# Five message-passing layers on one core: the vector engine's constants moved to a PSUM bank, a unit's fetch and clearing moved to the scalar engine, and one bank instead of two for the window sums

## The diff under test

- `IOTA` (its first 96 columns), the column `PIOTA`, and the rows `CROW` and `GROW` get copies in a PSUM bank `CONST`; `one_hot`, `shift` and the product of pass 2 read them there. `CROW` exists only there.
- `hot_T` becomes a scalar_tensor_tensor, `(DROW - FIRST) == PIOTA`, with `PIOTA` broadcast out of PSUM, instead of a tensor_scalar from SBUF.
- `PAG` has one bank in place of two, and TensorE's sum of a super-chunk now waits until the sum before it has been added to `AGG`.
- `fetch` (the copies to `Z`, `IU`, `XU`, and the clearing in `AGG`) goes from the vector engine to the scalar engine, as Copy activations.
- In pass 0 the exponential goes to the PSUM bank `NA` instead of in place in `NEG`, and the vector engine reads it there.
- The gathers stay as they were: written out, filled chunks alone. Waits move with the work.

```diff
-        PAG = [pb("PAG0", [P, 512]), pb("PAG1", [P, 512])]
+        PAG = pb("PAG", [P, 512])
+        CONST = pb("CONST", [P, 512])
+        IOTA_P = CONST[:, 0:WIN]
+        PIOTA_P = CONST[:, WIN:WIN + 1]
+        CROW_P = CONST[:, P:P + H]
+        GROW_P = CONST[:, 2 * P:2 * P + H]
...
# scalar engine
+            def copy(dst, src_):
+                return nc.scalar.activation(dst, src_, ACT.Copy)
+            def fetch(p, u, m):
+                copy(Z[0:m, :], AGG[0:m, bass.ds(u * UNIT, UNIT)])
+                if p in (2, 3):
+                    copy(IU[0:HALF, :], INV[0:HALF, bass.ds(u * 2, 2)])
+                last = copy(XU[0:HALF, :, :] if p else XU[0:HALF, :, 0:D],
+                            X[0:HALF, bass.ds(u * 2, 2), :] if p else X[0:HALF, bass.ds(u * 2, 2), 0:D])
+                last.then_inc(staged[p], 1)
+                act.wait_ge(staged[p], u + 1)
+                act.sem_inc(act_go, 1)
+                copy(AGG[:, bass.ds(u * UNIT, UNIT)], ZERO[:, :]).then_inc(cleared[p], 1)
...
-                    nc.scalar.activation(NEG[:, :], NEG[:, :], ACT.Exp).then_inc(l0_exp, 1)
+                    act.wait_ge(l0_pos, u + 1)
+                    nc.scalar.activation(NA[:, 0:2 * UNIT], NEG[:, :], ACT.Exp).then_inc(l0_exp, 1)
...
+                        if h == 0:
+                            act.wait_ge(added, i * SLOTS + (SUPERS * p + 2))
+                            act.sem_inc(act_go, 1)
                         stage_of_turn(act, turn_units, node[p], h)
...
# vector engine
-                return nc.vector.tensor_tensor(OH[:, b, :, :], IOTA[:, 0:WIN].unsqueeze(1).to_broadcast([P, GROUP, WIN]),
+                return nc.vector.tensor_tensor(OH[:, b, :, :], IOTA_P.unsqueeze(1).to_broadcast([P, GROUP, WIN]),
                                                d.unsqueeze(2).to_broadcast([P, GROUP, WIN]), ALU.is_equal)
...
-                return nc.vector.tensor_tensor(dst, dst, PAG[b][0:m, 0:WIN], ALU.add)
+                return nc.vector.tensor_tensor(dst, dst, PAG[0:m, 0:WIN], ALU.add)
...
-                nc.vector.tensor_scalar(MIXT[0:WIN, b, :], DROW[:, b, :], FIRSTP[0:WIN, bass.ds(t, 1)], None,
-                                        ALU.is_equal).then_inc(hotT_ready, 1)
+                nc.vector.scalar_tensor_tensor(MIXT[0:WIN, b, :], DROW[:, b, :], FIRST[0:WIN, bass.ds(t, 1)],
+                                               PIOTA_P[0:WIN, :].to_broadcast([WIN, SUPER]),
+                                               ALU.subtract, ALU.is_equal).then_inc(hotT_ready, 1)
...
-                nc.vector.tensor_tensor(rows_, rows_, CROW[:, :].unsqueeze(1).to_broadcast([P, GROUP, H]), ALU.add)\
+                nc.vector.tensor_tensor(rows_, rows_, CROW_P.unsqueeze(1).to_broadcast([P, GROUP, H]), ALU.add)\
                   .then_inc(bn_shifted, 1)
...
# TensorE
-                    last = mm(PAG[h % 2][0:m, 0:WIN], msg[:, j, 0:m], OH[:, h % 2, j, :], j == 0, j == GROUP - 1)
+                    last = mm(PAG[0:m, 0:WIN], msg[:, j, 0:m], OH[:, h % 2, j, :], j == 0, j == GROUP - 1)
...
-                pe.wait_ge(added, i * SLOTS + (SUPERS * p + h + 1))
+                pe.wait_ge(added, i * SLOTS + (SUPERS * p + h + 2))
```

More of the change, by code:

```diff
@@ L55 @@
 RMAX = bass.bass_isa.ReduceOp.max
-SPANS_READY, ROWS_READY, PREP_READY, TABLES_READY = 5, 31, 33, 35
+SPANS_READY, ROWS_READY, PREP_READY, TABLES_READY = 5, 33, 35, 38
 ROWS_OUT = 4 * 16
@@ L176, in gnn_kernel @@
         BC = sb("BC", [P, 3])
-        CROW = sb("CROW", [P, H])
         GROW = sb("GROW", [P, H])
@@ L420, in node0 @@
             def node0(u, stage):
+                if stage == 0:
+                    fetch(0, u, D + 1)
                 if stage == 1:
@@ L440, in node1 @@
             def node1(u, stage):
+                if stage == 0:
+                    fetch(1, u, H)
                 if stage == 1:
@@ L452, in node2 @@
             def node2(u, stage):
+                if stage == 0:
+                    fetch(2, u, D)
                 if stage == 1:
@@ L470, in node3 @@
                 if stage == 0:
+                    fetch(3, u, H)
                     nc.scalar.activation(HB, HT[:, bass.ds(u * UNIT, UNIT)], ACT.Relu,
@@ L497, in node4 @@
             def node4(u, stage):
+                if stage == 0:
+                    fetch(4, u, D)
                 if stage == 2:
@@ L519, in _ @@
             act.sem_inc(act_go, 1)
+            act.wait_ge(x_loaded, 16)
             for p in range(LAYERS):
+                if p and p != 3:
+                    act.wait_ge(x_kept[p - 1], UNITS)
                 if p == 2:
@@ L534, in _ @@
                             nc.scalar.activation(G[:, h, :, :], G[:, h, :, :], ACT.Relu).then_inc(bn_relu, 1)
+                        if h == 0:
+                            act.wait_ge(added, i * SLOTS + (SUPERS * p + 2))
+                            act.sem_inc(act_go, 1)
                         stage_of_turn(act, turn_units, node[p], h)
                 left = first_left(act)
+                act.wait_ge(added, SUPERS * (p + 1) + 2)
                 units(act, left, UNITS, node[p])
@@ L568, in _ @@
             link(nc.vector.tensor_scalar(IDENT[:, :], IOTA[:, :], PIOTA[:, 0:1], None, ALU.is_equal))
+            link(nc.vector.tensor_copy(IOTA_P, IOTA[:, 0:WIN]))
+            link(nc.vector.tensor_copy(PIOTA_P, PIOTA[:, :]))
             dve.wait_ge(spans_out, 1)
@@ L624, in _ @@
             dve.wait_ge(loaded, ALL_LOADED)
+            link(nc.vector.tensor_copy(GROW_P, GROW[:, :]))
             link(nc.vector.tensor_scalar(DI, SRC[:, :], float(R), None, ALU.mult))
@@ L640, in far_link, with add_window, add_super @@
                 dve.sem_inc(dve_go, 1)
-            def add_window(b, m, at):
+            def add_window(m, at):
                 dst = AGG[0:m, bass.ds(at, WIN)]
-                return nc.vector.tensor_tensor(dst, dst, PAG[b][0:m, 0:WIN], ALU.add)
-            def add_super(p, s, h, m):
-                b = h % 2
+                return nc.vector.tensor_tensor(dst, dst, PAG[0:m, 0:WIN], ALU.add)
+            def add_super(p, s, m):
                 w0 = dve.value_load(FIRST_I[0:1, bass.ds(s, 1)], min_val=0, max_val=N)
@@ L652, in add_super @@
                 dve.wait_ge(added, s + (SUPERS * p + 2))
-                add_window(b, m, w0).then_inc(added, 1)
+                add_window(m, w0).then_inc(added, 1)
             def far_super(p, s, h, m):
@@ L667, in far_super @@
                         dve.wait_ge(far_summed, dve.snap(far))
-                        far_link(add_window(b, m, within(w0 + it * WIN)))
+                        far_link(add_window(m, within(w0 + it * WIN)))
                     one_hot(b, targets(s)).then_inc(far_hot, 1)
@@ L710, in steps_of @@
                 return run, done
[L712 to L722, removed]
             def layer_norm(p, u, run, n=1, k=0):
@@ L757, in node0 @@
             def node0(u, stage):
-                if stage == 0:
-                    dve.wait_ge(x_loaded, 16)
-                    fetch(0, u, D + 1)
                 if stage == 1:
@@ L775, in node0 @@
                     dve.wait_ge(l0_exp, u + 1)
-                    nc.vector.scalar_tensor_tensor(NEG[:, :], NEG[:, :], -1.0, POS[:, :], ALU.add, ALU.add)\
+                    nc.vector.scalar_tensor_tensor(NEG[:, :], NA[:, 0:2 * UNIT], -1.0, POS[:, :], ALU.add, ALU.add)\
                       .then_inc(l0_elu, 1)
@@ L787, in node1 @@
             def node1(u, stage):
-                if stage == 0:
-                    fetch(1, u, H)
                 if stage == 3:
@@ L798, in node2 @@
             def node2(u, stage):
-                if stage == 0:
-                    fetch(2, u, D)
                 if stage == 2:
@@ L813, in node2 @@
                     nc.vector.tensor_tensor(GH[0:HALF, :, :], Y2[0:HALF, :, :],
-                                            GROW[0:HALF, :].unsqueeze(1).to_broadcast([HALF, 2, H]), ALU.mult)\
+                                            GROW_P[0:HALF, :].unsqueeze(1).to_broadcast([HALF, 2, H]), ALU.mult)\
                       .then_inc(h_ready, 1)
@@ L823, in batch_norm @@
             def batch_norm():
-                dve.wait_ge(l2_stats, UNITS)
+                dve.wait_ge(l2_stats, UNITS + 1)
                 nc.vector.bn_aggr(BMV[:, :], BST[:, :, :].rearrange("p u c -> p (u c)")).then_inc(bn_step, 1)
@@ L847, in batch_norm @@
                 dve.wait_ge(bn_rows, 1)
-                move(CROW[:, :], NA[:, 0:H]).then_inc(bn_step, 1)
+                move(CROW_P, NA[:, 0:H]).then_inc(bn_step, 1)
                 dve.wait_ge(bn_step, 9)
@@ L863, in add_normed @@
                                                          XU[0:HALF, a_, 0:D], ALU.mult, ALU.add) for a_ in range(2)])
-                if stage == 0:
-                    fetch(3, u, H)
                 if stage == 1:
@@ L880, in node4 @@
             def node4(u, stage):
-                if stage == 0:
-                    fetch(4, u, D)
                 if stage == 2:
@@ L895, in _ @@
```

(13 more changed lines are left out.)

## The computation

```python
# layer 0            aggr = segment_sum(x[src], dst);  h = elu((x + aggr) @ W1 + b1);  y = h @ W2 + b2
# layer 1            msg = relu(concat(x[src], x[dst], edge_attr) @ mW1 + mb1) @ mW2 + mb2
#                    aggregated = segment_sum(msg, dst)
#                    y = relu(concat(x, aggregated) @ uW1 + ub1) @ uW2 + ub2
# layer 2, first     h = l2norm(mean(x[src]) @ Wl1 + b1 + x @ Wr1)
# layer 2, second    h = relu(gamma1 * (h - mu) * rsqrt(var + BN_EPS) + beta1)
#                    out = l2norm(l2norm(mean(h[src]) @ Wl2 + b2 + h @ Wr2) + x)
# layer 3            msg = x[src] @ weight[etype];  out = segment_sum(msg, dst)
# after each layer   x = layernorm(y + x)
```

## Baseline

| | |
|---|---|
| time, median of 3 runs | 12121.48 us (12117.04 to 12131.18) |
| profiled execution: its own time | 12105.66 us |
| profiled execution: span | 12103.8 us |
| granted TensorE clock, mean | 0.568 |
| GpSimd busy | 7653.7 us (63%) |
| TensorE busy (matmul) | 5045.5 us (42%) |
| vector engine busy | 2702.6 us (22%) |
| scalar engine busy | 1101.1 us (9%) |
| indirect gathers | 5 passes of 1563 |

### Its profile

How to read it: one execution, slowest core, us unless ns; L and a number is a source line. 1 busy time by engine, 2 the same in 40 slices (tenths; PEclk the granted TensorE clock), 3 DMA queues, 4 the chain that set the end, 5 groups by cost and what they waited for, 6 DMA issues and landing times. The chain is left out here.

```text
span 12103.8 us, 120392 instructions
## 1 busy us (share of the span) xinstructions
PE 5045.5 (42%) x23638; PEld 4158.0 (34%) x23639; DVE 2702.6 (22%) x6801; ACT 1101.1 (9%) x1845; POOL 7653.7 (63%) x7822
## 2 busy tenths in 40 slices
PE   3454445444444444433333333555555542222222
PEld 2333333344444444332222322344444432222222
DVE  2111112122222222211111112333333321111111
ACT  1111111100000000000000000111111110000000
POOL 6666666555555555556666666676777656666666
PEclk7555555566666666655555555555555555555555
DMA  2111111122222222211111111222222211111111
GB/s 62 29 29 29 29 30 28 37 66 62 64 63 62 65 63 63 61 34 26 26 25 26 26 25 28 63 70 67 70 70 67 67 45 24 25 24 24 25 24 23
DMA packets 397619, 528.12 MB, mean 44 GB/s; under 512 B 175771, under 2 KB 233157, under 8 KB 396745
## 3 DMA queue, kind: packets, MB, share of 16 engines
q0 software_dynamic: 250080, 359.01, 13.2%
q1 hardware_dynamic: 57473, 82.38, 2.3%
q10 hardware_dynamic: 89255, 80.01, 2.2%
HBM read 443.56 MB, written 77.29 MB: 43 GB/s over the span
## 5 line engine op out<-in xcount | busy, mean ns | idle before, releaser
L940 PE MATMUL PAG<-OH,G 128*64 128x96 f32 (+2 forms) x12544 | 2323.7, 370 | 2638.0 <-issue 1385.8
L940 PEld LDWEIGHTS PAG<-OH,G 128*64 128x64 f32 (+2 forms) x12544 | 2079.1, 242 | 2898.3 <-issue 2880.0
L378 POOL DMA_INDIRECT G<-far_tab,SRC x1563 | 1501.7, 961 | 1387.6 <-DVE HT L909 892.5
L378 POOL DMA_INDIRECT G<-h_tab,SRC x1563 | 1587.9, 1016 | 716.8 <-issue 446.6
L378 POOL DMA_INDIRECT G<-x_tab,SRC x1563 | 1523.7, 975 | 770.4 <-issue 449.9
L378 POOL DMA_INDIRECT G<-in_x,SRC x1563 | 1517.9, 971 | 768.9 <-issue 449.6
L378 POOL DMA_INDIRECT G<-rel_tab,IDX x1563 | 1520.5, 973 | 763.5 <-issue 457.7
L644 DVE TENSOR_TENSOR AGG<-AGG,PAG 64x96 f32 (+2 forms) x980 | 245.9, 251 | 6491.0 <-remote 4136.5
L940 PE MATMUL PAG<-OH,HT 128*128 128x96 f32 x3136 | 611.2, 325 | 896.5 <-issue 888.5
L614 DVE TENSOR_TENSOR OH<-IOTA,DREL 128x768 f32<-128x768 f32 x981 | 931.8, 950 | 51.4 <-issue 46.8
L940 PEld LDWEIGHTS PAG<-OH,HT 128*128 128x128 f32 x3136 | 560.6, 244 | 960.1 <-issue 954.4
(11 more groups left out here) (142 smaller groups left out, 4205.0 us busy)
## 6 DMA issues: line engine op xcount, KB each, us to landing
rel_tab<-STG ACTq DMA_DIRECT2D x100, 500.0 KB
HT<-dst_rows SPq DMA_DIRECT2D x198, 192.0 KB
HT<-in_efT SPq DMA_DIRECT2D x198, 128.0 KB
G<-in_x,SRC POOLq DMA_INDIRECT x1563
G<-far_tab,SRC POOLq DMA_INDIRECT x1563
G<-x_tab,SRC POOLq DMA_INDIRECT x1563
G<-h_tab,SRC POOLq DMA_INDIRECT x1563
G<-rel_tab,IDX POOLq DMA_INDIRECT x1563
```

The costliest lines, as they stand in the source:

```text
L378: pool.indirect_dma_start(out=G[:, h, j, 0:tabs[p].shape[1]], out_offset=None, in_=tabs[p], in_offset=bass.IndirectOffsetOnAxis(ap=numbers ...
L940: return nc.tensor.matmul(dst, lhsT, rhs, start=start, stop=stop, skip_group_check=True)
```

## Timing with the edit

The kernel now needs 0.66% more time.

The changed kernel took 12198.97 us (median of 8 runs, 12185.51 to 12204.03), the kernel before 12119.26 us on the same chip (8 runs, 12100.51 to 12131.18): a ratio of 1.0066, with a 95% interval of 1.0055 to 1.0077. It is 80 us slower. The profiled executions span 12195.1 and 12103.8 us; the mean granted clock of TensorE is 0.565 and 0.568.

What follows compares the result with a forecast made beforehand. The prediction took GpSimd's stream of 1563 gathers to bound every pass, about 1950 us of some 2300 to 2900. It summed 12121 - 190 (faster gathers) + 20 (pass 1) to about 11,950 us, range 11,780 to 12,130.

Steps and rivals of the forecast that it cites:

- Vector work that reads one operand from PSUM no longer holds a gather up: Gathers run over 940 ns beside all-SBUF vector instructions, some 307 us; about 70% in passes 0, 2, 3, 4 should go.
- That excess lies on the path, so that 190 us less of gathering is 190 us less of time: GpSimd's gathers wait mostly for their own issue, so 190 us off passes 0, 2, 3 and 4 shortens the kernel equally.
- `hot_T` costs 90 us in all, net 20: Pass 1, vector engine: 0.75 to about 1.21 us, 196 times; part on the path, fetch gives little back, 20 us net loss.
- The single bank costs nothing: TensorE waits for one more addition, but that comes right after the sum before it, ten microseconds ahead: nothing counted.
- The fetch on the scalar engine gives little back: Pass 1: the fetch's departure from the vector engine gives back little, counted within the 20 us net loss.
- The named way to a slower kernel: Single bank and longer scalar work pass long pauses to GpSimd, 1.5 us or more in 245 turns: about 12,300 us; slower 0.17.

## Review

### Why the prediction was wrong

The prediction was 11,950 us and a faster kernel; 12,199 us and one slower by 0.66% were measured. The main cause: a shorter stream of gathers gains nothing here, since GpSimd must wait for its four slots to come back through TensorE and the vector engine, and the change lengthened those waits. It took 273 us off the gathers (1016 to 944 ns each in pass 3) and added 370 us to the waits. The largest part is pass 1, 72 us longer, where the new one-hot instruction `hot_T` takes 1.28 instead of 0.75 us ahead of every slot's return; pass 3 is 37 us longer, and there the constants in PSUM alone, with their faster gathers, cost 44 us on another chip; passes 0, 2 and 4 together kept 11 of the 133 us that came off their gathers. The single bank takes part: alone it cost 97 us.

- **Vector work that reads one operand from PSUM no longer holds a gather up: right.** The means fell from between 961 and 1016 ns to between 943 and 946, and 273 of some 300 us of excess went. It was the place of the operand alone: with only the constants moved between SBUF and PSUM, gathers of pass 3 took 1010 and 944 ns.
- **That excess lies on the path, so that 190 us less of gathering is 190 us less of time: wrong, and the step that failed.** It was argued from gathers that wait for nothing but their own issue "most of the time". That is true of seven in eight; nearly all waiting beyond it stands ahead of the first gather of a slot, and that wait grew by what the gathers had saved, and more. With the constants in PSUM instead of SBUF, and nothing else changed, the kernel was 53 us slower (12,361 against 12,308 us) although the gathers were faster in all passes; pass 3 had 3 pauses a turn instead of 2. The other way round, some 310 us of breaks added between the gathers of the changed kernel cost 2 us in all, but passes 0 and 1 became 122 us shorter and passes 2 to 4 became 115 us longer; so it does not show that the stream is free everywhere, only that the time does not follow it. In pass 4 before, the stretched gathers went with 62 pauses; at full speed there were 98, of about 3.2 us each, and the pass took 2 us longer.

- **`hot_T` costs 90 us in all, net 20: right in the first figure, too small in the second.** It grew by 0.52 us instead of 0.46, 103 us in all. The median turn of pass 1, on two chips on which the kernel before took the same time, was 58.7 us with the old form and 60.4 with the new, with the same gap at the loop's branch (below); 1.7 us times 49 turns is about 85 us. Pass 1 lost 72, although the gap at the branch also grew, from 2.8 to 3.3 us a turn, some 25 us. So some 40 us came back; from what is not shown. That it was the fetch, as the prediction had it, finds no support: with one bank and the old `hot_T`, pass 1 was 23 us longer with the fetch on the scalar engine.

- **The single bank costs nothing: wrong.** The kernel before with one bank and nothing else was slower by 0.83% (97 us). The addition does not come right after its sum: in that kernel TensorE waits for it 396 times, 3372 us in all, and 156 of these waits are longer than 10 us. Beside the fetch on the scalar engine the bank cost 46 us. With the second bank back in passes 0, 2 and 4 of the changed kernel, pass 0 was 38 us shorter, and passes 2 and 4 moved by +5 and -3 us.

- **The fetch on the scalar engine gives little back: right beside the single bank, wrong without it.** With two banks its move, together with the exponential of pass 0 written to PSUM, cost 0.41% (42 us, 12,219 to 12,262); with one bank the same two moves changed 12,316 to 12,308 us, which is within the noise.

- **The named way to a slower kernel** was that the bank and the scalar work let the engines' long pauses reach GpSimd, at 1.5 us a turn. That is close to what happened, with 370 us in 245 turns: 1.5 us a turn, of which the faster gathers paid 1.1. Its price was mis-added: 1.5 us a turn beyond what the gathers give back would be 12,490 us and not 12,300; net, 0.33 us a turn was measured. It had a chance of 0.17; with the waits for slots read as what answers to a shorter stream, it should have had the larger one.

- **Not seen at all: the gap at the loop's branch.** In pass 1 the vector engine stands still for 3.3 us after the branch that closes each turn, and where a second copy of the loop had no such gap (0.25 us) with the same instructions, a turn took 57.1 us instead of 60.4. The traces show fetches of instructions with it: 256 to 259 of them in each of passes 0, 1 and 3 before, where each turn has the gap, and in pass 1 alone after; 14 to 17 in every other pass; and half as many, 137 and 135, in passes 1 and 3 of the kernel whose first copy of the loop alone has the gap. The Trainium skill (Runtime: NRT & Kernel Launch, Instruction fetch mechanics) says that a taken branch out of the current window of pages must fetch its target before it goes on. The trace agrees. The gap stands in pass 1 both before and after, so apart from its growth it is not the loss. After the change passes 0 and 3 lost their gaps of 2.4 and 2.8 us and were not faster by them; in pass 3 of the kernel with two copies of the loop the median turn took 46.1 us with the gap and 46.3 without, so there it is hidden.

What stays open: the parts do not add up. Bank, fetch and constants are +141 us on one chip with `hot_T` as before, the whole change +80 us on another and +251 us on a third, and the kernel before itself differs by 180 us between chips; what in a chip does this no run tells. No chip ran the whole changed kernel with the old and with the new `hot_T`, so the share of `hot_T` rests on the turns of pass 1 alone. Nor was it found why the other engines are held up in passes 0, 2, 3 and 4 until GpSimd has been still for some 3 us, or why faster gathers bring more of these pauses.

### What to carry to other kernels

A busy queue is the bound only if nothing ends its idle time but its own issue; where one gather in eight waits for a buffer, cost the buffer's way back (landing, sum, addition, signal) before costing the gather. Here half a microsecond more on that way, and two steps of it tied to one PSUM bank, outweighed the 273 us taken off the gathers. And where a loop's branch shows a gap of 2 to 3 us in an engine's sequencer, compare a version with the loop's code moved or split before judging any other change: in pass 1 that was worth 3.3 us a turn, some 80 us in the 25 turns that lost the gap and as much as the whole change, and in pass 3 nothing.

### What the runs showed of the hardware

- The first packet of a gather of 128 rows came 1.64 us after the gather's start on GpSimd (5% to 50% of all gathers within 0.01 us, in the kernels before and after), and its last one some 0.5 us later; the semaphores tell that a slot's rows are there about 2.3 us after its last gather starts.
- While GpSimd issues gathers without a break, other sequencers often run in steps of 0.70 or 1.40 us from one register instruction to the next, which itself otherwise takes 0.04 to 0.05 us: the vector engine's records of the kernel after have some 2400 such steps, only about 35 of them in the first 4 us of a run of gathers, and 2 later than 3 us after its end. Other engines' starts are held up in the same stretches: in one of pass 2 a result of TensorE that had ended at 6024.05 was signalled at 6036.59. Pass 1 has few such steps (about 100).
- The same program ran in 12117 to 12298 us on four chips (profiled executions of 12106 and 12307 us at a granted clock of 0.568 and 0.569), and the changed one at 1.0066 and 1.0195 times its time on the first and the third.
